# Attention weights' divisions moved from GpSimd to VectorE, with a third buffer for weighed values and a ring of 8 weight tiles

## The edit

The inversion (`reciprocal` where it was `pow`) and the division are issued by VectorE instead of GpSimd, without the wait between a division's two halves. `un` has three buffers throughout (before: three in chunk 0, two later). The lag from a pair's end to its inversion is 4, 8, 6, 6 slots by chunk (before 4, 7, 4, 4), to its division 11 (9 for pair 7), 18, 14, 14 (before 11 and 9, 15, 12, 12). The ring of weight tiles has 8 places and its copies are waited for in groups of 4 (before 10 and 5). The last pair's division stands behind three `down` sections of the tail on VectorE.

```diff
--- before.py
+++ after.py
@@ -237,14 +237,14 @@
 assert all(slot_end(("gate", c, 0), -7) >= slot_end(("sq", c, 0)) + 6 for c in range(3))
 
 def inverse_lag(G):
-    return 7 if G // 8 == 1 else 4
+    return (4, 8, 6, 6)[G // 8]
 
 
 INVERT = {slot_of_pair(G) + NK[G // 8] + inverse_lag(G): G for G in range(8 * NCH - 1)}
 
 
 def divide_slot(G):
-    s = slot_of_pair(G) + NK[G // 8] + (11 if G < 7 else 9 if G == 7 else 15 if G < 16 else 12)
+    s = slot_of_pair(G) + NK[G // 8] + (11 if G < 7 else 9 if G == 7 else 18 if G < 16 else 14)
     if G // 8 == 1:
         s = max(s, slot_end(("wo", 0, 7)) + 1)
     return s
@@ -256,7 +256,7 @@
 
 
 def un_buf(G):
-    return G % 3 if G < 8 else G % 2
+    return G % 3
 
 
 def un_before(G):
@@ -333,8 +333,8 @@
     if _t not in CONV:
         CONV.append(_t)
 CONV_NO = {t: k for k, t in enumerate(CONV)}
-RING = 10
-CGRP = 5
+RING = 8
+CGRP = 4
 
 TILE_SLOT = {}
 for (_kind, _c, _m) in MAIN:
@@ -408,7 +408,7 @@
     VO = sb("VO", [128, 128 * 129], BF16, VOO)
     X = 98560
     ring = [sb(f"ring_{i}", [128, 1024], BF16, X + i * 2048) for i in range(RING)]
-    U = X + RING * 2048
+    U = X + RING * 2048 + 4096
     rinv = [sb(f"rinv_{i}", [128, 512], F32, U + 8192 + i * 2048) for i in range(2)]
     AT = U + 12288
     attn_a = [sb(f"attn_{p}", [128, 512], BF16, AT + p * 1024) for p in range(8)]
@@ -421,7 +421,7 @@
     L = XN2 + 8192
     th = [sb(f"th_{i}", [128, 512], F32, L + i * 2048) for i in range(2)]
     act_g = [sb(f"actg_{i}", [128, 512], F32, L + 4096 + i * 2048) for i in range(2)]
-    un = [sb(f"un_{i}", [128, 1024], F32, (U + i * 4096 if i < 2 else L)) for i in range(3)]
+    un = [sb(f"un_{i}", [128, 1024], F32, (U + i * 4096 if i < 2 else X + RING * 2048)) for i in range(3)]
     rsq = [sb(f"rsq_{k}", [128, 512], BF16, L + k * 1024) for k in range(8)]
     upc = [sb(f"upc_{i}", [128, 512], F32, L + 8192 + i * 2048) for i in range(2)]
     cen = [sb(f"cen_{i}", [128, 512], F32, L + (12288 + i * 2048 if i < 2 else 8192 + (i - 2) * 2048))
@@ -526,7 +525,6 @@
     un_ev = sem("un_ev")
     den_inv = sem("den_inv")
     nrm = sem("nrm")
-    nrm_low = sem("nrm_low")
 
     tile_mm = sem("tile_mm")
     st_mm = sem("st_mm")
@@ -752,28 +749,6 @@
                 e.wait_ge(ex_mul, 5 + k)
                 convert(k)
 
-            def invert_sums(G):
-                b = G % 2
-                e.wait_ge(ld_dcol[b], 32 * (G // 2 + 1))
-                if G >= 2:
-                    e.wait_ge(st_dinv[b], 16 * (G // 2))
-                e.tensor_tensor(dinv[b], dcol[b], minus_one, ALU.pow).then_inc(den_inv, 1)
-
-            def divide(G):
-                c, p, b = G // 8, G % 8, G % 2
-                to = attn_of(c)[p]
-                e.wait_ge(ld_rinv[b], 32 * (G // 2 + 1))
-                if c == 1:
-                    wait_tile(e, "wo", 0, 7)
-                elif c == 3:
-                    wait_tile(e, "wo", 1, 7)
-                u = un[un_buf(G)]
-                e.tensor_mul(to[0:64, :], u[0:64, 0:512], rinv[b][0:64, :]).then_inc(nrm_low, 1)
-
-                e.wait_ge(nrm_low, G + 1)
-                e.tensor_mul(to[64:128, :], u[64:128, 512:1024], rinv[b][64:128, :]).then_inc(nrm, 1)
-                e.wait_ge(nrm, G + 1)
-
             def centre2(c, m):
                 if m == 0:
                     e.wait_ge(ln2_mean, c + 1)
@@ -787,10 +762,6 @@
                 e.tensor_mul(h[m], act_g[m % 2], upc[m % 2]).then_inc(h_done, 1)
 
             for n in range(NSLOT):
-                if n in INVERT:
-                    invert_sums(INVERT[n])
-                if n in DIVIDE:
-                    divide(DIVIDE[n])
                 if n in CONV_AT:
                     if n > 0:
                         e.wait_ge(s_exp, n)
@@ -800,8 +771,6 @@
                 for (kind, c, m) in READ_AT[n]:
                     if kind == "up":
                         hidden(c, m)
-            invert_sums(8 * NCH - 1)
-            divide(8 * NCH - 1)
             for (kind, c, m) in TAIL:
                 if kind == "sq":
                     for k in range(8):
@@ -1318,6 +1287,25 @@
                              exsc[n % 2][:, x % 2 * 512:x % 2 * 512 + 512],
                              f_bank(("eb", c, m))).then_inc(f_sem(("eb", c, m)), 1)
 
+            def invert_sums(G):
+                b = G % 2
+                e.wait_ge(ld_dcol[b], 32 * (G // 2 + 1))
+                if G >= 2:
+                    e.wait_ge(st_dinv[b], 16 * (G // 2))
+                e.reciprocal(dinv[b], dcol[b]).then_inc(den_inv, 1)
+
+            def divide(G):
+                c, p, b = G // 8, G % 8, G % 2
+                to = attn_of(c)[p]
+                e.wait_ge(ld_rinv[b], 32 * (G // 2 + 1))
+                if c == 1:
+                    wait_tile(e, "wo", 0, 7)
+                elif c == 3:
+                    wait_tile(e, "wo", 1, 7)
+                u = un[un_buf(G)]
+                e.tensor_mul(to[0:64, :], u[0:64, 0:512], rinv[b][0:64, :])
+                e.tensor_mul(to[64:128, :], u[64:128, 512:1024], rinv[b][64:128, :]).then_inc(nrm, 1)
+
             def apply2(c, m):
                 if m == 0:
                     e.wait_ge(ln2_rstd, c + 1)
@@ -1360,6 +1348,10 @@
                         early += 1
                     reduce_round(*r, na)
                     na += 1
+                if n in INVERT:
+                    invert_sums(INVERT[n])
+                if n in DIVIDE:
+                    divide(DIVIDE[n])
                 for (c, m) in APPLY_AT.get(n, ()):
                     apply2(c, m)
                 for key in READ_AT[n][early:]:
@@ -1368,7 +1360,12 @@
 
                     e.wait_ge(v_mm, 16)
                     e.memset(vo[:, 96:128, 64:65], 1.0).then_inc(v_ones, 1)
-            for key in TAIL:
+            G = 8 * NCH - 1
+            invert_sums(G)
+            for key in TAIL[:3]:
+                section(key)
+            divide(G)
+            for key in TAIL[3:]:
                 section(key)
                 if key[0] == "sq":
                     for m in range(8):
```

More of the change, by code:

```diff
@@ L459, in build @@
     cells = sb("cells_sb", [128, 4], F32, CO + 1568)
-    half = sb("half_sb", [128, 1], F32, SM + 768)
-    minus_one = sb("minus_one", [128, 8], F32, CO + 3264)
+    half = sb("half_sb", [128, 1], F32, CO + 3264)
     mpart = [sb(f"mpart_{i}", [128, 32], F32, CO + 1600 + i * 128) for i in range(2)]
@@ L740, in _ @@
             e.memset(half, -0.5).then_inc(p_const, 1)
-            e.memset(minus_one, -1.0).then_inc(p_const, 1)
             for i, name in enumerate(("wqkT", "wq2T", "wk2T")):
                 e.dma_start(out=wqk_sb[i], in_=din[name]).then_inc(ld_wqk[i], 16)
-            e.wait_ge(p_const, 2)
+            e.wait_ge(p_const, 1)
             for T in range(16):
```

## The computation

```python
n = layernorm(x)
A1 = q1 . k1          # 16 heads, rank 4
A2 = q2 . k2          # 16 heads, rank 8
logits = where(causal, A1 * A2 * 32**-0.5, -inf)
out = softmax(logits) @ v            # head_dim 64
x = x + out @ Wo.T + bo
n = layernorm(x)
x = x + (silu(n @ wg.T) * (n @ wu.T)) @ wd.T     # hidden 3072, int weights / 127
```

## Baseline

| | |
|---|---|
| time, median of 3 | 1141.72 us (1134.1 to 1142.61) |
| profiled execution | 1141.29 us, span 1139.7 us (slowest core) |
| TensorE busy | 1017.0 us, 89% |
| VectorE busy | 545.1 us, 48% |
| ScalarE busy | 517.6 us, 45% |
| GpSimd busy | 379.1 us, 33% |
| GpSimd: inversion L760, 32 times | 1656 ns each |
| VectorE: addition of 128x512 f32, L1352 | 685 ns each |
| chain that ended last | PE 61%, DMA 19%, issue 5%, SPq 4%, POOL 4%, DVE 4% |

### One profiled run, no edit

The page is one execution under the profiler, slowest core; times in us unless marked ns, Lnnn a source line. Parts: engine busy times, 40 slices in busy tenths (PEclk is TensorE's granted clock), DMA queues, the critical chain, the costliest instruction groups (busy, mean ns, idle before and its releaser), DMA issues.

```text
span 1139.7 us, 20029 instructions; the slowest of 8 cores (1111.3 to 1139.7 us)
## 1 busy us (share of the span) xinstructions
PE 1017.0 (89%) x5995; PEld 420.0 (37%) x6112; DVE 545.1 (48%) x656; ACT 517.6 (45%) x684; POOL 379.1 (33%) x379
## 2 busy tenths in 40 slices
PE   3778887694997799999999999999999999799998
PEld 1343332241332333433333333333333334344443
DVE  4464554266453445567655555577555211341111
ACT  2544444353554455446555564455655561133310
POOL 5441343226445443213333322104323331053310
PEclk9899998897998999999999999999999999899999
DMA  7965579695697898663633534552542345645553
GB/s 199 234 114 79 89 117 166 111 151 106 105 146 152 133 144 156 157 162 74 150 98 101 132 93 104 141 157 68 141 102 78 111 113 130 181 145 156 150 172 113
DMA packets 96089, 148.96 MB, mean 131 GB/s; under 512 B 34154, under 2 KB 38762, under 8 KB 94442
## 3 DMA queue, kind: packets, MB, share of 16 engines
q10 hardware_dynamic: 50080, 88.63, 29.9%
q0 software_dynamic: 3280, 23.86, 16.0%
q1 hardware_dynamic: 42628, 35.19, 13.1%
HBM read 157.52 MB, written 29.49 MB: 164 GB/s over the span
## 4 chain that ended last, share of the span: by engine, by line
PE 61%; DMA 19%; issue 5%; SPq 4%; POOL 4%; DVE 4%; ACT 2%; ACTq 0%; DVEq 0%; POOLq 0%
PE ps L963 39%; PE ps L954 9%; DMA rinv<-rscr 6%; PE ps L938 6%; DMA rscr<-dinv 5%; DMA mrow<-mneg 4%; PE ps L921 4%; DMA xt<-xr 3%; SPq L599 1%; DVE mpart L1275 1%; DVE xn L1325 1%; PE ps L896 1%; ACT Pt L1166 1%; SPq L637 1%; POOL cen L782 1%
## 5 line engine op out<-in xcount | busy, mean ns | idle before, releaser
L1275 DVE TENSOR_REDUCE mpart<-ps 128x2 f32<-128x1024 f32 (+2 forms) x320 | 340.5, 1064 | 277.8 <-PE ps L921 173.1
L1166 ACT ACTIVATE Pt<-ps 128x1024 bf16<-128x1024 f32 (+1 forms) x320 | 286.5, 895 | 261.8 <-PE ps L938 139.8
L963 PE MATMUL ps<-xn,ring 128*128 128x512 bf16 x1500 | 361.4, 382 | 15.4 <-ACT upc L1206 7.9
L963 PEld LDWEIGHTS ps<-xn,ring 128*128 128x128 bf16 x1536 | 149.1, 98 | 194.7 <-issue 28.6
L787 POOL TENSOR_TENSOR h<-actg,upc 128x512 bf16<-128x512 f32 x96 | 121.4, 1266 | 282.3 <-ACT upc L1206 276.2
L954 PE MATMUL ps<-Pt,VO 128*128 128x512 bf16 (+3 forms) x605 | 170.0, 359 | 10.0 <-issue 5.3
L963 PE MATMUL ps<-h,ring 128*128 128x512 bf16 x750 | 175.6, 379 | 1.4 <-DVE actg L1346 0.5
L921 PE MATMUL ps<-K,Q 33*128 33x512 bf16 (+3 forms) x640 | 113.8, 350 | 26.8 <-DVE mpart L1275 26.5
L1346 DVE SCALAR_TENSOR_TENSOR actg<-th,ps 128x512 f32<-128x512 f32 x96 | 65.8, 685 | 142.3 <-ACT th L1199 129.9
L938 PE MATMUL ps<-Q,K 33*128 33x512 bf16 (+3 forms) x640 | 116.3, 360 | 8.3 <-ACT Pt L1166 5.7
L963 PEld LDWEIGHTS ps<-h,ring 128*128 128x128 bf16 x768 | 74.5, 98 | 87.9 <-issue 2.3
(11 more groups left out here) (70 smaller groups left out, 646.2 us busy)
## 6 DMA issues: line engine op xcount, KB each, us to landing
ring<-wscr ACTq DMA_DIRECT2D x320, 256.0 KB, 3.7
xt<-xr SPq DMA_DIRECT2D x16, 512.0 KB, 8.8
rinv<-rscr SPq DMA_DIRECT2D x64, 128.0 KB, 5.0
out<-resid SPq DMA_DIRECT2D x32, 256.0 KB, 4.1
wscr<-wgT POOLq DMA_DIRECT2D x24, 256.0 KB, 6.5
wscr<-wuT POOLq DMA_DIRECT2D x24, 256.0 KB, 8.2
wscr<-wdT POOLq DMA_DIRECT2D x24, 256.0 KB, 9.1
resid<-xT SPq DMA_DIRECT2D x22, 256.0 KB, 5.3
```

The lines of the kernel that those rows point to most:

```text
L963: mm = e.matmul(fb, ring[t % RING][:, k * 128:(k + 1) * 128], rhs[k], start=(first and k == 0), stop=(last and k == 7))
L1166: e.activation(Pt[n % 2].rearrange("p (a t) -> p a t", a=2)[:, :, off:512], S_PS.rearrange("p (a t) -> p a t", a=2)[:, :, off:512], AF.Exp ...
L1275: e.reduce_max(mpart[G % 2].rearrange("p (a x) -> p a x", a=2)[:, :, qt * 4 + rd:qt * 4 + rd + 1], A_PS.rearrange("p (a t) -> p a t", a=2) ...
```

## A guess before measuring

The prediction took TensorE to bound the kernel where attention and feed-forward work fill each other, but not in the second and third query chunks. Sum: 1141.7 - 24 - 8 - 5 - 2.5 + 10 = 1112 us, range 1093 to 1136.

## Timing with the edit

New time over old: 0.9947, so faster.

The changed kernel takes 1134.27 us in the median of 20 runs, the kernel before 1140.84 us in the same comparison; the ratio is 0.9947, with a 95% interval of 0.9928 to 0.9966. That is a gain of 0.5%, some 6 us, where 29.7 us were forecast. The profiled executions of the two kernels show no difference at all (1141.29 us and a span of 1139.7 us for both), so they are read stage by stage, and the ratios of the timed runs decide on the sums.

What follows compares the result with a forecast made beforehand.

Steps and rivals of the forecast that it cites:

- 24 of ScalarE's waits: Second and third query chunks: ScalarE's 4 waits for a division before copying into `un`, 24.4 us, nearly all to go.
- 8 of low clock: In and behind the stalls of the second and third query chunks: about 8 us that TensorE's low clock cost, to go.
- 5 in the middle stall: At 260 to 280 us: a late division precedes the centring for the second normalisation on GpSimd; 5 of 11 us go.
- 10 us of cost: First chunk, lags kept: VectorE waits in order for dcol, maxima behind it and TensorE behind them; about 10 us lost.
- 2.5 us of gain: Start of the tail: a division takes 1.4 us instead of 2.5, the 1.7 us inversion almost vanishes; 2.5 us gained.
- the stall at 215 to 230 us: TensorE idle 7.5 us, clock 0.62; said to follow from the dinv, rinv, division chain before ScalarE's copy into `un`.
- its work little: VectorE, 48% busy, takes on 32 times two products of about 0.65 us, some 42 us; little of it reaches TensorE.
- a ring of 8 tiles: Ring of weight tiles: 8 tiles said to be still enough, with no term in the sum.

## Afterwards

### Why the prediction was too high, point by point

**The main cause.** The change gained 0.5% (ratio 0.9947, some 6 us) and not the 30 us forecast, because the third buffer and the new lags were worth far less than the 37 us booked for them (24 of ScalarE's waits, 8 of low clock, 5 in the middle stall). With the buffers, the lags and the ring alone, the inversions and divisions left on GpSimd, the kernel took 0.9930 and 0.9892 of the kernel before on two chips, a gain of some 8 and 12 us. ScalarE's waits went, but the DMA round trips behind them stayed as late as they were (`rscr` landed in 8.5 us before and 9.0 us after, median of the eight cores, 300 to 400 us), and TensorE stopped at other readers of them. That these round trips are late because of the weights' conversion is shown by leaving half of the conversions out: the landing fell to 4.3 us, and the changed kernel took 1121.76 us, 0.9737 of the kernel before. The engine is not where the forecast failed: 10 us of cost less 2.5 us of gain were booked for it, and moving the inversions and divisions to VectorE alone cost 0.5%, some 6 us.

**That ScalarE's waits for `un` would go: right.** On the slowest core ScalarE waited 25.1 us over the span for a division, and with the change on no core at all. With the buffers and lags alone, the divisions still on GpSimd, it is at most 5.5 us on every core.

**That their 24 us, and 8 us of low clock behind them, would be gained: wrong, and the largest miss.** Three things stood against it.

- The sum took the slowest core's trace for all. Over the eight cores these waits were 5 to 33 us, 18 in the mean.
- Behind one of them a second wait was ready. The prediction said that the stall at 215 to 230 us follows from the copy into `un`. On the slowest core that holds for its first part: TensorE stood 6.4 us behind that copy, and then 2.8 us more for pair 7's division, which the first section of the output projection needs and whose lag of 9 slots is not changed. With the change the first wait is gone and TensorE waits 10.4 us for pair 7, which is 3.4 to 12.6 us over the eight cores; the first two pairs of the second chunk took 54.8 us in both kernels. With the projection freed of pair 7 they took 47.8 us, where a kernel that differs in this and in its later divisions took 57.1 us on the same chip, and the time fell by 0.9%.
- What pairs 10 to 15 gained, the next two lost. Pairs 10 to 15 went from 143.0 to 129.4 us, and the first two pairs of the third chunk from 60.9 to 71.5 us. Every kernel tried with full conversion traffic, other than the kernel before, has 70 to 75 us there, with either engine, with two or three buffers, with VectorE's work doubled; with half of the conversions it is 61.2 us. In that stretch the DMA engines are at 0.96 of their time (400 to 420 us, slowest core), and the small transfers of the division and of the maxima land late. The Trainium skill says in DMA: Bandwidth & Descriptors, in the section Issuing engines are not separate DMA queues, that transfers begun by ScalarE, SyncE or GpSimd run on the same 16 engines and interleave. The traces agree: a transfer of 4 KB that SyncE issues lands in 4.3 us instead of 9.0 (median of the eight cores, 300 to 400 us) when GpSimd issues half as many conversions.

The 8 us of clock were not gained either: the mean granted clock of the eight cores was 0.971 before and 0.972 after, and at 340 to 360 us on the slowest core it fell to 0.66, where it was 0.74.

**That the middle stall, with the second normalisation, would lose 5 of its 11 us: right.** At 260 to 280 us TensorE is idle for 5.5 us where it was 11.0, on the slowest core; counting TensorE's gaps of over 1 us in that stall, it is 5 to 6 us on the eight cores where it was 7 to 16. With the buffers and lags alone it was 4 to 7 us, but for one core of sixteen in two profiles with 12 us; with the engine alone it stayed at 9 to 15 us. So the later division brought this, and not the engine that does it.

**That the end of the kernel would gain 2.5 us: right in kind.** From the last copy into `un` to the end the mean of the cores went from 181.2 to 180.3 us, a gain of 0.9 us. Against the kernel with the new buffers, lags and ring but the division on GpSimd, on one chip, it is 180.6 to 183.8 us.

**That VectorE's waiting in order would cost 10 us and its work little: near in the sum, not shown in its parts.** The engine alone has a ratio of 1.0051 (1.0025 to 1.0078), and on another chip the changed kernel is 1.0052 times the one with the buffers alone: some 6 us for waits and work together. VectorE does wait, 49.4 us for dcol and rinv on the slowest core, and its two longest waits (12.4 and 10.4 us) stand beside an idle TensorE. But with such waits put into VectorE's queue and the divisions left on GpSimd the kernel took 1135.45 us, and without them 1136.01. They were shorter there (27 against 39 us in the mean of the cores), and each of the two ratios has an interval of some 0.3% to either side, so a cost of a few us is not excluded. That they mostly fall where TensorE would have stopped for the same transfer anyway is likely but not shown. The work does reach TensorE: with the products made twice, 46 us more on VectorE, the time rose by 2.6%, some 29 us, and TensorE's waits for late maxima from 27.3 to 38.8 us. The prediction judged the work by VectorE's share of the span, 48%, and put it at nothing. How much of the first 6 us is work is not separated.

**That a ring of 8 tiles is enough: not contradicted.** The kernel with the new buffers and lags includes it and gained 0.7% and 1.1% on two chips. From the last copy into `un` to the end it took 183.8 us where the kernel before took 181.2; whether the ring or the lags do that was not tried.

**Left open.** The first two pairs of the third chunk grew from 61 to 71 us with the change. That conversion traffic makes them long is shown by the run with half of it. Why the kernel before, with the same traffic, needs only 61 us is not known. It is not that the gain in pairs 10 to 15 comes back there: with the engine alone changed pairs 10 to 15 took 147.2 us, no less than the 143.0 of the kernel before, and the next two still 71.1. Nor do the landings tell the kernels apart: in those two pairs `rinv` landed in 9.9 us before and in 6.0 us after (median of the eight cores). What TensorE stops for differs: on the slowest core it is 7.0 us behind VectorE's wait for rinv with the change, and with the divisions on GpSimd 5.6 us for the transfer of the maxima and 6.6 us for a product of GpSimd. Nor is a gain always lost there: freeing the projection of pair 7 gained 7.8 us by the end of pair 15, against the kernel with later divisions, and 7.1 us were left two pairs later.

### What to carry to other kernels

When a wait for a buffer disappears and the transfer that filled the wait does not get shorter, look for the next reader of that transfer before you book the gain, and look whether a second wait ends at the same time; here the output projection of the first chunk took up one of the stalls whole. When transfers of a few KB land in 10 to 20 us, find the bulk traffic beside them and move that first. Book a gain from the waits of all cores and not of the slowest alone. Work moved to an engine that is half idle over the span is not free: try it doubled, since the second copy shows how steep the cost can be.

### What the runs showed of the hardware

- The landing of a 4 KB transfer from SBUF to memory (`rscr`, 300 to 400 us) took 9.0 us in the median of 34 on eight cores (3.5 to 19.4), and 4.3 us in the median of 40 (2.4 to 8.6) with half of the conversions left out. On the slowest core it was 13.7 us at a DMA share of 0.92, and 3.8 us at 0.79.
- The same half-tile product took 1.26 us on GpSimd and 0.67 to 0.69 us on VectorE, and the inversion of 128x8 numbers 1.66 us as a power on GpSimd and 0.19 us as a reciprocal on VectorE. The faster operations did not make the kernel faster by themselves: the engine alone made it 0.5% slower.
- The changed kernel against the one before had a ratio of 0.9947 in one comparison and 0.9982 (0.9946 to 1.0018) on a single other chip, and the kernel before took from 1140.84 to 1160.48 us from chip to chip. So kernels half a per cent apart are compared on one chip.
